# The adjacency's transpose and the first layer's projection in one stage, with the heads' scores as products of W a

**Trace summary.** How to read it: one execution, slowest core, us unless ns; L and a number is a source line. 1 busy time by engine, 2 the same in 40 slices (tenths; PEclk the granted TensorE clock), 3 DMA queues, 4 the chain that set the end, 5 groups by cost and what they waited for, 6 DMA issues and landing times. The chain is left out here.

```text
span 3966.6 us, 72128 instructions
## 1 busy us (share of the span) xinstructions
PE 3268.2 (82%) x28000; PEld 2229.6 (56%) x28000; DVE 2483.2 (63%) x3503; ACT 1455.3 (37%) x1999; POOL 501.4 (13%) x608
## 2 busy tenths in 40 slices
PE   3698988987777799997689986639949777999999
PEld 3378977973335444444546743428848646844444
DVE  6638964974327877706999993759979732123333
ACT  4238954861223233213232211256666422211111
POOL 0001000000114301104412220301101100000000
PEclk9899999998898899998899998869979898999999
DMA  6106111122425200004513310710011222021120
GB/s 217 55 21 228 42 27 35 50 58 98 145 92 183 90 16 22 22 16 134 180 45 116 104 55 16 302 65 19 19 48 32 68 81 98 24 78 62 56 74 29
DMA packets 166373, 309.51 MB, mean 78 GB/s; under 512 B 64856, under 2 KB 89432, under 8 KB 158680
## 3 DMA queue, kind: packets, MB, share of 16 engines
q1 hardware_dynamic: 138928, 218.40, 16.8%
q0 software_dynamic: 27328, 89.68, 5.9%
HBM read 209.26 MB, written 97.71 MB: 77 GB/s over the span
## 5 line engine op out<-in xcount | busy, mean ns | idle before, releaser
L1477 PE MATMUL o<-Xa,WT 128*128 128x512 f32 x1024 | 446.1, 594 | 0.0
L680 PE MATMUL acc<-R,M 128*128 x12288 | 396.5, 194 | 20.4 <-DVE M L630 17.0
L680 PEld LDWEIGHTS acc<-R,M 128*128 128x128 bf16 x12288 | 386.9, 98 | 33.4 <-issue 29.0
L1634 DVE SCALAR_TENSOR_TENSOR below<-E,th 128x2048 bf16<-128x2048 f32 x160 | 386.3, 2470 | 1.4
L892 PE MATMUL acc<-R,above 128*128 x2048 | 365.3, 250 | 25.1 <-DVE under L848 24.8
L1501 PE MATMUL zps<-XW,edges 128*128 128x256 bf16 x3072 | 344.8, 276 | 47.8 <-issue 19.1
L696 ACT ACTIVATE M<-arow,fac 128x2048 bf16<-128x2048 f32 x192 | 365.4, 2001 | 10.3 <-DMA arow<-arow_dram 10.3
L892 PE MATMUL acc<-R,under 128*128 x2048 | 364.4, 249 | 0.0
L1501 PEld LDWEIGHTS zps<-XW,edges 128*128 128x128 bf16 x3072 | 302.7, 99 | 93.1 <-issue 48.8
L1477 PEld LDWEIGHTS o<-Xa,WT 128*128 128x128 f32 x1024 | 193.9, 191 | 239.9 <-issue 239.9
L832 ACT ACTIVATE above<-arow,fac 128x1024 bf16<-128x1024 f32 x256 | 277.9, 1140 | 137.4 <-PE acc L892 127.7
(11 more groups left out here) (311 smaller groups left out, 4998.9 us busy)
## 6 DMA issues: line engine op xcount, KB each, us to landing
edges<-tiles_dram SPq DMA_DIRECT2D x64, 512.0 KB, 3.8
arow<-arow_dram SPq DMA_DIRECT2D x24, 1024.0 KB, 4.9
raw<-in_adj SPq DMA_DIRECT2D x16, 1024.0 KB, 4.9
a<-in_adj SPq DMA_DIRECT2D x16, 1024.0 KB, 6.9
XW<-parts SPq DMA_DIRECT2D x16, 768.0 KB, 7.9
seq_dram<-seq POOLq DMA_DIRECT2D x32, 256.0 KB, 2.3
seq<-seq_dram SPq DMA_DIRECT2D x64, 128.0 KB, 2.1
tiles_dram<-adjT POOLq DMA_DIRECT2D x16, 512.0 KB, 8.9
```

The lines of the kernel that those rows point to most:

```text
L680: ins = nc.tensor.matmul(acc[t // per][:, t % per].rearrange("p v w -> p (v w)"), M[m][:, t * P:(t + 1) * P], R[:, bass.ds(j, 1), p, cols( ...
L1477: ins = nc.tensor.matmul(o[:], WT[u % 2][:, j, :], Xa[:, j, :], start=(j == 0), stop=(j == NT - 1))
L1634: ins = nc.vector.scalar_tensor_tensor(out=junk[u], in0=Ev[:, u, :], scalar=th[:, u:u + 1], in1=Ev[:, u, :], op0=ALU.is_ge, op1=ALU.mult, ...
```

**Starting point.**

- time, median of 3: 3968.73 us (3967.85 to 3970.33)
- the profiled execution: 3968.3 us, span 3966.6 us
- busy share: PE 82%, PEld 56%, DVE 63%, ACT 37%, POOL 13%
- granted clock of TensorE, mean: 0.929

**Reference program.**

```python
h = jnp.maximum(_layernorm(x, axis=-1), 0.0)          # x: 2048 x 512, float32
seq = (h @ W_seq).reshape(N, H, DH)                   # N = 2048, H = 16, DH = 32
score1 = jnp.einsum('nhd,d->hn', seq, a1)
score2 = jnp.einsum('nhd,d->hn', seq, a2)
scores = leaky_relu(score1[:, :, None] + score2[:, None, :], negative_slope=0.2)
scores = scores + (1.0 - adj)[None, :, :] * MASK_VAL  # adj: 2048 x 2048, float32
attn = softmax(scores, axis=-1)
hidden = jnp.einsum('hij,jhd->ihd', attn, seq).reshape(N, D_IN)
...
# second layer, which uses the row sums of adj
S = S + jnp.eye(n, dtype=X.dtype)
R = S / jnp.clip(S.sum(axis=1, keepdims=True), 1e-12)
```

**Modification.**

`transpose_adjacency` and `heads_project` become one stage, `adjacency_project`, whose loop over 16 row tiles is written out instead of being a loop on the engines. Each step casts and transposes one tile of the adjacency and normalises, transposes and projects one tile of x. The scores are no longer formed on VectorE: TensorE first forms W a (512 x 32) from the transposed weights and a block matrix of a1 and a2, and then multiplies each tile of h by it, four matmuls of 32 columns more a tile. The relu moves from VectorE into ScalarE's copy out of PSUM. The raw adjacency gets three buffers, x a ring of four. The host hands in W_seq transposed and the blocks of a. A later layer of the kernel (`norm_project`) already forms its scores in this manner, with 16 columns.

```diff
@@ -154,62 +154,187 @@
                                         pattern=[[-1, P]], channel_multiplier=1)
 
 
-def transpose_adjacency(pr, c, adj):
+def adjacency_project(pr, c, adj, x_dram, w, w_turned, a_blocks, seq_dram, scores, H, DH):
+
 
     nc = pr.nc
     adjT, inv_deg = c["adjT"], c["inv_deg"]
+    RAWS, RING = 3, 4
     with pr.stage():
-        raw = [pr.sb(f"raw{u}", [P, N]) for u in range(2)]
+        raw = [pr.sb(f"raw{u}", [P, N]) for u in range(RAWS)]
         cast = [pr.sb(f"cast{u}", [P, N], BF16) for u in range(2)]
-        turned = [pr.ps(f"turned{u}", [P, NT, P], BF16) for u in range(2)]
-        loaded = [pr.sem(f"loaded{u}") for u in range(2)]
-        cast_done = pr.sem("cast_done")
-        turn_done = pr.sem("turn_done")
-        kept = pr.sem("kept")
-        order = pr.sem("order_degree")
+        x = [pr.sb(f"x{u}", [P, D]) for u in range(RING)]
+        wsb, wts, blocks, wa = pr.sb("w", [P, KC, D]), pr.sb("wt", [P, KC, D]), pr.sb("blocks", [P, KC, 2 * H]), pr.sb("wa", [P, KC, 2 * H])
+        h, seq = ([pr.sb(f"{n}{u}", [P, D]) for u in range(2)] for n in ("h", "seq"))
+        hT = [pr.sb(f"hT{u}", [P, KC, P]) for u in range(2)]
+        stats, mv, std, rstd = ([pr.sb(f"{n}{u}", [P, v]) for u in range(RING)] for n, v in (("stats", 6), ("mv", 2), ("std", 1), ("rstd", 1)))
+        turned_a = [pr.ps(f"turned_a{u}", [P, NT, P], BF16) for u in range(2)]
+        turned_h, sc = pr.ps("turned_h", [P, KC, P]), pr.ps("sc", [P, D])
+        proj = [pr.ps(f"proj{u}", [P, D]) for u in range(2)]
+        raw_loaded = [pr.sem(f"raw_loaded{u}") for u in range(RAWS)]
+        x_loaded = [pr.sem(f"x_loaded{u}") for u in range(RING)]
+        w_loaded, wt_loaded = pr.sem("w_loaded"), pr.sem("wt_loaded")
+        seq_stored = [pr.sem(f"seq_stored{u}") for u in range(2)]
+        cast_done, turn_a_done, kept = pr.sem("cast_done"), pr.sem("turn_a_done"), pr.sem("kept")
+        mv_done, std_done, h_done, turn_h_done, hT_done, wa_done, wa_out, proj_done, seq_done = (pr.sem(n) for n in (
+            "mv_done", "std_done", "h_done", "turn_h_done", "hT_done", "wa_done", "wa_out", "proj_done", "seq_done"))
+        order_stats, order_h, order_deg = pr.sem("order_stats"), pr.sem("order_h"), pr.sem("order_degree")
         block = pr.block()
 
         @block.sync
         def _(sp):
+            def load_x(t):
+                sp.dma_start(x[t % RING][:], x_dram[cols(t, P), :]).then_inc(x_loaded[t % RING], 16)
+
+            def load_raw(t):
+                sp.dma_start(raw[t % RAWS][:], adj[cols(t, P), :]).then_inc(raw_loaded[t % RAWS], 16)
+
+            load_x(0)
+            load_raw(0)
+            sp.dma_start(wts[:], w_turned.rearrange("(k p) n -> p k n", p=P)).then_inc(wt_loaded, 16)
+            sp.dma_start(blocks[:], a_blocks.rearrange("(k p) n -> p k n", p=P)).then_inc(wt_loaded, 16)
+            load_x(1)
+            load_raw(1)
+            sp.dma_start(wsb[:], w.rearrange("(k p) n -> p k n", p=P)).then_inc(w_loaded, 16)
+            load_x(2)
+            load_raw(2)
+            load_x(3)
+            for t in range(RAWS, NT):
+                sp.wait_ge(cast_done, t - RAWS + 1)
+                load_raw(t)
+                if t >= RING:
+                    sp.wait_ge(h_done, t - RING + 1)
+                    load_x(t)
+
+        @block.gpsimd
+        def _(pool):
+            for t in range(NT):
+                pool.wait_ge(seq_done, t + 1)
+                pool.dma_start(seq_dram[cols(t, P), :], seq[t % 2][:]).then_inc(seq_stored[t % 2], 16)
             for u in range(2):
-                sp.dma_start(raw[u][:], adj[cols(u, P), :]).then_inc(loaded[u], 16)
-            with sp.Fori(1, NT // 2) as i:
-                for u in range(2):
-                    sp.wait_ge(cast_done, 2 * i + u + 1)
-                    sp.dma_start(raw[u][:], adj[cols(2 * i + u, P), :]).then_inc(loaded[u], 16)
+                pool.wait_ge(seq_stored[u], 16 * (NT // 2))
 
         @block.vector
         def _(dve):
-            dve.sem_inc(cast_done, 2)
-            with dve.Fori(0, NT // 2) as i:
-                for u in range(2):
-                    dve.wait_ge(loaded[u], 16 * i + 16)
-                    nc.vector.tensor_reduce(inv_deg[:, bass.ds(2 * i + u, 1)], raw[u][:], AX.X, ALU.add)
-                    dve.wait_ge(turn_done, 2 * i + u + 1)
-                    nc.vector.tensor_copy(cast[u][:], raw[u][:]).then_inc(cast_done, 1)
-            link = Link(dve, order)
-            dve.wait_ge(cast_done, NT + 2)
+            def spread(t):
+                r = t % RING
+                dve.wait_ge(x_loaded[r], 16 * (t // RING) + 16)
+                Link(dve, order_stats, t)(nc.vector.bn_stats(stats[r][:], x[r][:]))
+                nc.vector.bn_aggr(mv[r][:], stats[r][:]).then_inc(mv_done, 1)
+
+            def norm(t):
+                r = t % RING
+                dve.wait_ge(mv_done, t + 1)
+                dve.wait_ge(std_done, t + 1)
+                Link(dve, order_h, t)(nc.vector.reciprocal(rstd[r][:], std[r][:]))
+                if t >= 2:
+                    dve.wait_ge(turn_h_done, t - 1)
+                nc.vector.tensor_scalar(h[t % 2][:], x[r][:], mv[r][:, 0:1], rstd[r][:, 0:1], ALU.subtract, ALU.mult).then_inc(h_done, 1)
+
+            def cast_rows(t):
+                dve.wait_ge(raw_loaded[t % RAWS], 16 * (t // RAWS) + 16)
+                nc.vector.tensor_reduce(inv_deg[:, t:t + 1], raw[t % RAWS][:], AX.X, ALU.add).then_inc(order_deg, 1)
+                if t >= 2:
+                    dve.wait_ge(turn_a_done, t - 1)
+                nc.vector.tensor_copy(cast[t % 2][:], raw[t % RAWS][:]).then_inc(cast_done, 1)
+
+            spread(0)
+            spread(1)
+            norm(0)
+            for t in range(NT):
+                cast_rows(t)
+                if t + 1 < NT:
+                    norm(t + 1)
+                if t + 2 < NT:
+                    spread(t + 2)
+            link = Link(dve, order_deg, NT)
+            link.upto(0)
             link(nc.vector.tensor_scalar(inv_deg[:], inv_deg[:], 1.0, 1e-12, ALU.add, ALU.max))
             link(nc.vector.reciprocal(inv_deg[:], inv_deg[:]))
 
         @block.tensor
         def _(pe):
-            pe.sem_inc(turn_done, 2)
-            with pe.Fori(0, NT // 2) as i:
-                for u in range(2):
-                    pe.wait_ge(cast_done, 2 * i + u + 3)
-                    pe.wait_ge(kept, 2 * i + u + 1)
-                    for j in range(NT):
-                        ins = nc.tensor.transpose(turned[u][:, j, :], cast[u][:, j * P:(j + 1) * P], c["id16"][:])
-                    ins.then_inc(turn_done, 1)
+            def scorers():
+
+                pe.wait_ge(wt_loaded, 32)
+                for m in range(KC):
+                    for k in range(KC):
+                        ins = nc.tensor.matmul(sc[:, m * 2 * H:(m + 1) * 2 * H], wts[:, k, m * P:(m + 1) * P], blocks[:, k, :],
+                                               start=(k == 0), stop=(k == KC - 1))
+                ins.then_inc(wa_done, 1)
+
+            def turn_rows(t):
+                pe.wait_ge(cast_done, t + 1)
+                if t >= 2:
+                    pe.wait_ge(kept, t - 1)
+                for j in range(NT):
+                    ins = nc.tensor.transpose(turned_a[t % 2][:, j, :], cast[t % 2][:, j * P:(j + 1) * P], c["id16"][:])
+                ins.then_inc(turn_a_done, 1)
+
+            def turn_h(t):
+                pe.wait_ge(h_done, t + 1)
+                if t:
+                    pe.wait_ge(hT_done, t)
+                for k in range(KC):
+                    ins = nc.tensor.transpose(turned_h[:, k, :], h[t % 2][:, k * P:(k + 1) * P], c["id32"][:])
+                ins.then_inc(turn_h_done, 1)
+
+            def project(t):
+                if t == 0:
+                    pe.wait_ge(w_loaded, 16)
+                    pe.wait_ge(wa_out, 1)
+                pe.wait_ge(hT_done, t + 1)
+                if t:
+                    pe.wait_ge(seq_done, t)
+                for k in range(KC):
+                    nc.tensor.matmul(sc[:, 0:2 * H], hT[t % 2][:, k, :], wa[:, k, :], start=(k == 0), stop=(k == KC - 1))
+                for k in range(KC):
+                    ins = nc.tensor.matmul(proj[t % 2][:], hT[t % 2][:, k, :], wsb[:, k, :], start=(k == 0), stop=(k == KC - 1))
+                ins.then_inc(proj_done, 1)
+
+            scorers()
+            turn_h(0)
+            for t in range(NT):
+                turn_rows(t)
+                if t + 1 < NT:
+                    turn_h(t + 1)
+                project(t)
 
         @block.scalar
         def _(act):
-            act.sem_inc(kept, 2)
-            with act.Fori(0, NT // 2) as i:
-                for u in range(2):
-                    act.wait_ge(turn_done, 2 * i + u + 3)
-                    nc.scalar.copy(adjT[:, :, cols(2 * i + u, P)], turned[u][:]).then_inc(kept, 1)
+            def root(t):
+                act.wait_ge(mv_done, t + 1)
```

(64 more changed lines are left out.)

**Predicted.** TensorE was taken to bound the merged stage at 6.9 us a tile; 15 + 7 + 2 + 110 + 5 = 139 us to the next stage instead of 183, 44 us less, gave 3925 us, range 3912 to 3939.

**After the run.** Run time went down by 1.7%.

The changed kernel takes 3898.59 us (3897.45 to 3904.14), against 3968.29 us of the kernel before beside it: the ratio is 0.9827, with a 95% interval from 0.981 to 0.9844, some 70 us less. The forecast had the direction, but its 3925 us and the low end of its range, 3912 us, lie above the measured time.

A forecast was written before the change was run, and what follows sets the result against it.

The forecast's parts named there:

- How the second stage was read: Old second stage: TensorE bounds it and VectorE waits; the two old stages together end at 183.2 us.
- TensorE sets the pace: Merged pass over 16 tiles: TensorE has most work, 6.9 us a tile, against VectorE's 5.2 and ScalarE's 3.6.
- The price of a tile: Merged pass: 5.13 us plus 1.89 us of adjacency transposes, less a small wait, taken as 6.9 us; 16 tiles 110 us.
- the later layer's period of 5.13 us: Later layer's projection with score products: tile period from 2556.32 to 2561.45 us, transposes of h and a small wait included.
- 1.89 us of adjacency transposes: Merged pass: TensorE's adjacency transposes add 1.89 us a tile, as read in the old first stage.
- the 139 us of the forecast: Start of the next stage after the merged one: 139 us, not 183, so 44 us less.
- The start: Ahead of the merged pass: loads of a raw tile and turned weights to about 15 us, then W a, 7.0 us.
- The 2 us for a slow first tile: Start of the merged pass: 2 us for a cold first projection.
- the 5 us at the end: Behind the merged pass: 4 to 5 us of copies, the store and the stage's end.
- The feared lower clock: Merged stage: busy TensorE gets the lower clock throughout, 10.9 us a tile, kernel about 3989 us; chance of slower 0.02.

**Why the forecast was right in direction and too small in size.**

**The main cause.** The kernel became some 70 us faster (3898.59 us against 3968.29, ratio 0.9827, interval 0.981 to 0.9844) because two stages in which TensorE waited became one pass in which it never rests. Before, it was busy for 30.2 of the 71 us of the adjacency stage, where VectorE waited for loads and TensorE for VectorE; it then stood for 12.6 us until the first tile of the second stage was normalised, and it waited there for VectorE again. Up to the start of the next stage it was busy for 102.7 us and idle for 80.5. Now it is busy for 99.7 us and idle for 16.7, and its pass over the tiles takes 92.8 us, at 5.67 us a tile. The next stage starts at 116.4 us instead of 183.2, and these 66.8 us are the gain but for 4 us behind, which the scatter of the same code there (14 us over all profiled executions) covers.

**Both halves of the change are needed.** With the score products on TensorE and the two stages kept the kernel took 3968.7 us, ratio 1.0011, the next stage 1.4 us later: TensorE's waits for VectorE were gone and the second stage's pass was 6.7 us shorter, but W a and its loads had it start 8.0 us later. With the two stages joined and the scores still on VectorE it took 3928.5 us, the next stage 45.8 us earlier, with a period of 7.53 us that VectorE sets. Both together: 66.8 us earlier. The products on TensorE make the joined pass 26.0 us shorter (118.8 to 92.8) and start it 4.8 us later. A third buffer for the raw adjacency in the old two stages, with its loops written out, brought 14.9 us of stage time (3956.1 us), which needed no joining.

**How the second stage was read: half right.** The forecast took it that TensorE bounds the second stage and VectorE waits. TensorE waited there for VectorE too, 27.3 us with the 12.6 at the start. The forecast did not build its sum on this.

**TensorE sets the pace: right.** The forecast said that TensorE and not VectorE bounds the joined stage, with VectorE at 5.2 us a tile; the means of VectorE's instructions add up to 5.05. With the adjacency's transposes issued twice the period rose from 5.67 to 6.56 us and the kernel took 3912.0 us: nothing of it was absorbed.

**The price of a tile: the step that failed.** The forecast took the later layer's period of 5.13 us, added 1.89 us of adjacency transposes and took 0.1 us off for a wait, 6.9 us. The tile takes 5.67 us. Of the 1.23 us too much, 1.00 us is the transposes: issuing the sixteen of each tile a second time cost 0.89 us. The forecast had read their price in a stage in which TensorE had little to do, waited 1.4 or some 3.4 us before each tile, and ran them at the slower of two speeds; in the joined pass they run at the faster one. With matmuls of zeros put between them in the old stage, the same sixteen transposes took 1.06 us from first start to last end in place of 1.89, while the stage became only 1.4 us shorter. The remaining 0.23 us lies in the later layer's period. TensorE waited 0.24 us in it, and only 0.12 had been taken off; the other 0.12 is that its groups follow one another less closely there, as transposes of h, projection and score products take 4.77 us a tile where TensorE never waits (the two stages kept, with the score products on TensorE), and 4.77 with 0.90 for the adjacency is the 5.67 measured. The 5.13 us is also the shorter of two periods that alternate there, 5.13 and 5.58. Over 16 tiles the step is 19.3 us (110 less 16 periods of 5.67) of the 22.6 us by which the next stage started earlier than the 139 us of the forecast, and 16 us of it are the transposes. Without these 16 us the forecast would have been 3909 us with 3896 as the low end, and the measured 3898.6 would lie inside.

**Why the profile did not warn of it.** The granted clock reads 1.00, the 2.4 GHz level, in the adjacency stage before as in the joined pass. But in the joined kernel with the scores on VectorE the same sixteen transposes took 1.89 us where the granted clock read 0.50, the 1.2 GHz level (76.0 to 77.6 us), and 1.07 us where it read 1.00 (83.5 to 84.4 us). So their 1.89 us in the old adjacency stage is the duration of the lower level, and the column's 1.00 does not fit it; the first sixteen of the joined pass took 1.91 us with the column at 1.00 as well. Why it reads so there stays open. By the Trainium skill, "TensorE: Matmul & The Clock Gate", section "What you observe", 128-column bf16 matmuls in a row stand about 107 ns apart at first and 56 ns once the engine has been busy. The traces agree for transposes, from first start to the start of what follows: 1.68 us / 16 = 105 ns at a granted clock of 0.50, 0.90 us / 16 = 56 ns in the joined pass.

**The start: 3.4 us too long.** The loads ahead of W a were put at 15 us and landed at 11.55. W a took 7.04 us, as in the later layer (7.01), 6.85 us of it until the next transposes start. The 2 us for a slow first tile were about right (92.8 us of pass less 16 periods of 5.67 us leaves 2.1), and so were the 5 us at the end (5.2 us, from 111.23 to 116.39). Together: 11.55 + 6.85 + 92.8 + 5.2 = 116.4 us.

**The feared lower clock: not seen.** Against the forecast's way to a slower kernel, the granted clock read 1.00 for the whole pass, though TensorE was busy without a break, and the durations say the same from the second tile on: each takes 5.67 us. Where the clock did fall, TensorE had waited: in the second stage before it read 0.50 at 121.7 to 125.0 us, behind a wait of 4.7 us.

**A thing that the forecast did not look at.** It counted engine work and took it that loads would be on time. They are, but by a small margin of order: with two raw buffers, x was issued behind a load that waits for a buffer, VectorE waited 74.8 us for x, the period became about 10 us and the kernel took 3954.7 us. With two buffers and x issued ahead of that wait it took 3899.9 us. The Trainium skill, "DMA: Bandwidth & Descriptors", section "Anatomy of one DMA — SWDGE (gpsimd) path", says, of transfers that GpSimd issues, that DMA engines do not wait on semaphores and that any such wait happens on the issuing sequencer. For these loads, which SyncE issues, the trace with two raw buffers agrees: the load of x is issued at 70.16 us, right behind the adjacency's at 69.79, although its own buffer had long been free.

**What to carry to other kernels.**

Where two neighbouring stages walk over the same number of tiles and each leaves another engine idle, cost the joined stage per tile and engine, and move work from the engine that would then be fullest; the move was worth nothing before the joining here and 21 us behind it. Take an instruction's price from a stretch where the engine is as busy as it will be after the change: the sixteen transposes read 1.89 us in a stage with little work for TensorE and cost 0.89 us in a full stream. Compare the durations of an instruction that stands in both stretches, and do not go by the granted clock alone. In a queue that waits for buffers, issue first what its consumer needs first; a load with a free buffer behind one without is late by the other's wait.

**What the runs showed of the hardware.**

- Sixteen 128 x 128 bf16 transposes took 1.89 us where the granted clock read 0.50 and 1.07 us where it read 1.00, both in the joined kernel with the scores on VectorE and behind waits of 2.57 and 1.11 us; behind a wait of 2.58 us they took 1.07 us too, so the wait right before them does not decide it.
- They also took 1.89 us in the adjacency stage before, where the granted clock read 1.00; with ten matmuls of zeros behind each sixteen they took 1.06 us there. In the full stream of the joined pass sixteen more cost 0.89 us.
- Four 128 x 128 float32 matmul products with 32 columns took 0.98 us a tile, and the later layer's with 16 columns 0.96 us: between 16 and 32 columns the number hardly matters.
- TensorE was busy for 92.8 us without a rest and the granted clock read 1.00 throughout, while it read 0.92 over 90 us of the projection stage before, in which TensorE waited; what sets that was not tried.
